# xt rows gathered in the node stage, and POOL's node-stage arithmetic given to DVE

### What does this kernel compute?

```python
# layer 1, per node (ft2: the attention-weighted sum over its edges)
rst = _layernorm(ft2 + feat, ln_g, ln_b)
h = rst @ W1 + b1
h = jnp.where(h > 0, h, alpha * h)
ffn = h @ W2 + b2
rst = _layernorm(rst + ffn, ln_g, ln_b)
x = x + rst
# layer 2
h = jnp.maximum(_layernorm(x, axis=-1), 0.0)
xt = jnp.matmul(h, weight).reshape(-1, heads, out_ch)
row, col = src, dst
alpha_l = jnp.einsum('ehd,hd->eh', xt[row], attn_l)
alpha_r = jnp.einsum('ehd,hd->eh', xt[col], attn_r)
alpha = jax.nn.softmax(jax.nn.leaky_relu(alpha_l + alpha_r, 0.01), axis=1)
tmp = jnp.einsum('nh,nhd->nd', alpha[:n], xt[col[:n]])
x = x + jnp.broadcast_to(tmp[:, None, :], (n, heads, out_ch)).reshape(n, -1)
# inputs: src random in 0..6249; dst = sort(int(6250 * u ** 2)), u uniform in 0..1, 200000 of them
```

### Which lines change?

- The gathers of xt rows by `dst` leave the output stage. POOL issues them in the node stage. Gather t waits until as many tiles are stored as the largest `dst` of tile t needs (`need`, worked out on DVE from the last `dst` of each tile; SyncE counts stored tiles in `xt_stored`).
- A DMA fills all of `xt_tab` with zeros at the start of the node stage, and the first store waits for it.
- POOL's six tensor operations per tile are gone. DVE's two normalising operations become centring with gain (subtract mean, times gain), followed by a second fused one (times 1/std, plus shift); `rst + b2` and `y + x` also run on DVE.
- The output stage gathers only al rows, and waits for the xt rows by part.

```diff
@@ -30,6 +30,9 @@
 LOADS = 4
 PER = (NT - 1) // LOADS
 EPS = 1e-5
+ROUND = 1.5 * 2.0 ** 23
+PER_PART = 7
+PARTS = -(-NT // PER_PART)
 SCALE = 1.0 / 16.0
 
 
@@ -734,6 +739,9 @@
     stA, stC, stD = take([P, 6]), take([P, 6]), take([P, 6])
     mvA, mvC, mvD = take([P, 2]), take([P, 2]), take([P, 2])
     sdA, sdC, sdD, eps = take([P, 1]), take([P, 1]), take([P, 1]), take([P, 1])
+    zero = take([P, F + H])
+    c.xg = take([P, NT, F + H])
+    c.after = at
     assert at <= 52600, at
     ps = T.psum
     rstT_ps, h2T_ps = ps[:, 0, 0:F], ps[:, 4, 0:F]
...
@@ -779,6 +789,9 @@
 
         @block.sync
         def _(sp):
+            sp.dma_start(last_dst[0:1, 0:NT - 1], T.dst[0:(NT - 1) * P].rearrange("(t p) -> t p", p=P)[:, P - 1:P].rearrange("t p -> p t"),
+                         allow_slow_non_contiguous=True).then_inc(last_in, 16)
+            sp.dma_start(last_dst[0:1, NT - 1:NT], T.dst[N - 1:N].unsqueeze(0)).then_inc(last_in, 16)
             for tile, src in ((w1, T.W1.rearrange("(k p) n -> p k n", p=P)), (w2, T.W2.rearrange("(k p) n -> p k n", p=P)),
                               (wx[:, :, 0:F], T.weight.rearrange("(k p) n -> p k n", p=P)),
                               (att[:, 0, :], T.attn_r.rearrange("h d -> (h d)").partition_broadcast(P)),
@@ -800,25 +813,44 @@
             sp.dma_start(c.edge_src, T.src[0:NT * P].rearrange("(t p) -> p t", p=P), allow_slow_non_contiguous=True).then_inc(idx_in, 16)
             sp.dma_start(c.edge_dst, T.dst[0:NT * P].rearrange("(t p) -> p t", p=P), allow_slow_non_contiguous=True).then_inc(idx_in, 16)
 
+
+            sp.wait_ge(x_clear, 2)
+            sp.dma_start(T.xt_tab.rearrange("(t p) f -> p t f", p=P), bcast(zero.unsqueeze(1), 1, NT)).then_inc(xt_zero, 16)
+
             def body(j, b, turn):
                 if window(j, -2):
                     sp.wait_ge(summed, j + 1)
                     load_h(j + 2, b)
                 if window(j, 2):
-                    sp.wait_ge(x_clear, 1)
                     wait(sp, x2_ready, j - 3)
                     load_x(j - 2, b)
                 if window(j, 4):
+                    if isinstance(j, int) and j == 4:
+                        sp.wait_ge(xt_zero, 16)
                     sp.wait_ge(xt_ready, j - 3)
                     store(j - 4, b)
+                if window(j, 5):
+
+                    sp.wait_ge(xt_out[1 - b], 32 * (turn - 2 + b))
+                    sp.sem_inc(xt_stored, 1)
 
             def store(t, b):
                 sp.dma_start(T.xt_tab[bass.ds(t * P, P), :], xt[:, b, 0:F + H]).then_inc(xt_out[b], 16)
                 sp.dma_start(T.al_tab[bass.ds(t * P, P), :], xt[:, b, F + H:F + 2 * H]).then_inc(xt_out[b], 16)
             loop(sp, body)
-            sp.wait_ge(idx_in, 32)
-            sp.wait_ge(xt_out[0], 32 * (NT // 2 + 1))
-            sp.wait_ge(xt_out[1], 32 * (NT // 2))
+            sp.wait_ge(xt_stored, NT)
+
+        @block.gpsimd
+        def _(pool):
+
+            pool.wait_ge(idx_in, 32)
+            pool.wait_ge(need_ready, 1)
+            for t in range(NT):
+                tiles = pool.value_load(need[0:1, t:t + 1], min_val=1, max_val=NT)
+                pool.wait_ge(xt_stored, tiles)
+                pool.sem_inc(gather_begins, 1)
+                pool.indirect_dma_start(out=c.xg[:, t, :], out_offset=None, in_=T.xt_tab[:, :],
+                                        in_offset=bass.IndirectOffsetOnAxis(ap=c.edge_dst[:, t:t + 1], axis=0)).then_inc(c.xg_in[t // PER_PART], 16)
 
         @block.vector
         def _(v):
@@ -829,6 +861,7 @@
                 ins.then_inc(setup, 1)
                 v.wait_ge(setup, done[0])
             nc.vector.memset(xin[:, :, :], 0.0).then_inc(x_clear, 1)
+            nc.vector.memset(zero, 0.0).then_inc(x_clear, 1)
 
             link(nc.vector.tensor_scalar(rden, acc4[:, 0:NT, :, D], 1.0e-30, None, ALU.max))
             link(nc.vector.reciprocal(rden, rden))
@@ -842,6 +875,14 @@
                     link(nc.vector.tensor_tensor(attw, wx[:, k, 0:F], att[:, d, :], ALU.mult))
                     link(nc.vector.tensor_reduce(wx[:, k, F + d * H:F + (d + 1) * H], attw.rearrange("p (h d) -> p h d", h=H), AX, ALU.add))
 
+
+            v.wait_ge(last_in, 32)
+            link(nc.vector.tensor_copy(last_f, last_dst))
+            link(nc.vector.tensor_scalar(last_f, last_f, 0.5, 1.0 / P, ALU.add, ALU.mult))
+            link(nc.vector.tensor_scalar(last_f, last_f, 0.5, ROUND, ALU.add, ALU.add))
+            link(nc.vector.tensor_scalar(last_f, last_f, ROUND, None, ALU.subtract))
+            nc.vector.tensor_copy(need, last_f).then_inc(need_ready, 1)
+
             def average(st, mv, st_sem, var_sem, t):
                 v.wait_ge(st_sem, t + 1)
                 v.sem_inc(stats_begun, 1)
@@ -853,10 +894,9 @@
 
             def body(j, b, turn):
                 a, hidden, c2, d1 = window(j, 0), window(j, 1), window(j, 3), window(j, 4)
-                ra, yc = r[:, b, :], y[:, 1 - b, :]
+                ra, yc, ro = r[:, b, :], y[:, 1 - b, :], rst[:, b, :]
 
                 if a:
-                    wait(v, rst_ready, j - 1)
                     nc.vector.tensor_tensor(ra.rearrange("p (h d) -> p h d", h=H),
                                             acc4[:, bass.ds(j, 1), :, 0:D].rearrange("p a h d -> p (a h) d"),
                                             bcast(rden[:, bass.ds(j, 1), :].rearrange("p a h -> p (a h)").unsqueeze(2), 2, D),
@@ -864,7 +904,6 @@
                 if c2:
                     v.wait_ge(rb_ready, j - 2)
                     v.wait_ge(ffn_mm, j - 2)
-                    wait(v, x2_ready, j - 4)
                     nc.vector.tensor_tensor(yc, ffn_ps, tile_of(accF[:, :, 0:F], j - 3), ALU.add).then_inc(y_ready, 1)
                 if a:
                     v.wait_ge(scaled, j + 1)
@@ -889,20 +928,33 @@
                 if d1:
                     average(stD, mvD, st_D, var_D, j - 4)
                 if c2:
+                    v.wait_ge(var_C, j - 2)
+                    nc.vector.scalar_tensor_tensor(yc, yc, mvC[:, 0:1], gain, ALU.subtract, ALU.mult).then_inc(y_centred, 1)
+                if a:
+                    v.wait_ge(var_A, j + 1)
+                    nc.vector.scalar_tensor_tensor(ra, ra, mvA[:, 0:1], gain, ALU.subtract, ALU.mult).then_inc(rst_centred, 1)
+                if c2:
                     invert(sdC, std_C, inv_C, j - 3)
                 if a:
                     invert(sdA, std_A, inv_A, j)
-                if c2:
-                    v.wait_ge(inv_C, j - 2)
-                    nc.vector.tensor_scalar(yc, yc, mvC[:, 0:1], sdC[:, 0:1], ALU.subtract, ALU.mult).then_inc(y_normed, 1)
-                if a:
-                    v.wait_ge(inv_A, j + 1)
-                    nc.vector.tensor_scalar(ra, ra, mvA[:, 0:1], sdA[:, 0:1], ALU.subtract, ALU.mult).then_inc(r_normed, 1)
                 if d1:
                     invert(sdD, std_D, inv_D, j - 4)
+                if a:
+                    v.wait_ge(rst_centred, j + 1)
+                    v.wait_ge(inv_A, j + 1)
+                    wait(v, rstT_mm, j - 1)
+                    nc.vector.scalar_tensor_tensor(ro, ra, sdA[:, 0:1], shift, ALU.mult, ALU.add).then_inc(rst_ready, 1)
+                if c2:
+                    v.wait_ge(y_centred, j - 2)
+                    v.wait_ge(inv_C, j - 2)
+                    nc.vector.scalar_tensor_tensor(yc, yc, sdC[:, 0:1], shift, ALU.mult, ALU.add).then_inc(y_shift, 1)
+                if d1:
                     v.wait_ge(inv_D, j - 3)
                     wait(v, h2T_mm, j - 4)
                     nc.vector.tensor_scalar(z, x2, mvD[:, 0:1], sdD[:, 0:1], ALU.subtract, ALU.mult).then_inc(z_ready, 1)
+                if a:
+                    v.wait_ge(rst_ready, j + 1)
+                    nc.vector.tensor_tensor(tile_of(accF[:, :, 0:F], j), ro, b2, ALU.add).then_inc(rb_ready, 1)
                 if hidden:
 
                     wait(v, ffn_mm, j - 2)
@@ -910,37 +962,11 @@
                         v.wait_ge(halves, KH * (j - 1) + k + 1)
                         nc.vector.scalar_tensor_tensor(hid[:, 1 - b, k, :], below[:, k, :], slope[:, k:k + 1], above[:, k, :],
                                                        ALU.mult, ALU.add).then_inc(hid_ready, 1)
+                if c2:
+                    v.wait_ge(y_shift, j - 2)
+                    v.wait_ge(x_in[1 - b], 16 * (turn - 1 + b))
+                    nc.vector.tensor_tensor(tile_of(accF[:, :, 0:F], j - 3), yc, xin[:, 1 - b, :], ALU.add).then_inc(x2_ready, 1)
             loop(v, body)
-
-        @block.gpsimd
-        def _(pool):
-            pool.wait_ge(w_in, 16 * 10)
-
-            def body(j, b, turn):
-                a, c2 = window(j, 0), window(j, 3)
-                ra, yc, ro = r[:, b, :], y[:, 1 - b, :], rst[:, b, :]
-
-                if c2:
-                    pool.wait_ge(y_normed, j - 2)
-                    nc.gpsimd.tensor_tensor(yc, yc, gain, ALU.mult).then_inc(y_gain, 1)
-                if a:
```

(55 more changed lines are left out.)

### Where does the old version spend its time?

One profiled execution on the slowest core, in us unless ns is written; L12 is line 12 of the kernel. 1 busy time (PEld: TensorE's weight loads), 2 busy tenths in 40 slices (PEclk: granted clock), 3 DMA queues, 4 the chain that ended last, 5 costly groups with the idle time before them and its releaser, 6 DMA issues. The chain is left out here.

```text
span 3431.7 us, 82092 instructions
## 1 busy us (share of the span) xinstructions
PE 3148.6 (92%) x18201; PEld 2594.0 (76%) x18202; DVE 2875.6 (84%) x8905; ACT 2692.6 (78%) x9968; POOL 2064.4 (60%) x2159
## 2 busy tenths in 40 slices
PE   4989999999999999999999999999999987999910
PEld 2658888888888888888888888888888867999800
DVE  5349999988989898998989898899989877999923
ACT  1349998989989998988999999899999975777700
POOL 0046666666666666666666666666666643444466
PEclk7989999999999999999999999999999988999955
DMA  6357767776767766776667676777667752111134
GB/s 189 140 159 205 200 204 202 202 203 201 205 199 205 201 205 199 201 203 201 204 203 204 201 205 201 203 202 203 203 202 206 202 160 43 48 46 46 44 65 93
DMA packets 358981, 592.80 MB, mean 173 GB/s; under 512 B 130136, under 2 KB 238294, under 8 KB 358774
## 3 DMA queue, kind: packets, MB, share of 16 engines
q0 software_dynamic: 144400, 467.07, 45.7%
q1 hardware_dynamic: 208234, 119.00, 13.9%
q10 hardware_dynamic: 6316, 6.40, 0.6%
HBM read 556.37 MB, written 35.89 MB: 173 GB/s over the span
## 5 line engine op out<-in xcount | busy, mean ns | idle before, releaser
L527 POOL DMA_INDIRECT arena<-kv_tab,arena x1756 | 1747.5, 995 | 858.2 <-issue 551.3
L633 ACT ACTIVATE arena<-arena 128x64 f32<-128x64 f32 x7024 | 1767.9, 335 | 0.0
L657 PE MATMUL psum<-arena 128*128 128x260 f32 x3512 | 1050.1, 408 | 0.0
L647 PE MATMUL psum<-arena 128*128 x3512 | 875.8, 392 | 10.8 <-ACT arena L616 10.8
L647 PEld LDWEIGHTS psum<-arena 128*128 128x128 f32 x3512 | 634.7, 191 | 86.2 <-issue 12.4
L548 DVE TENSOR_TENSOR arena<-arena,psum 128x1024 f32<-128x1024 f32 x439 | 536.1, 1221 | 142.5 <-DMA arena<-kv_tab,arena 136.4
L657 PEld LDWEIGHTS psum<-arena 128*128 128x128 f32 x3512 | 566.0, 191 | 63.7 <-issue 0.6
L588 DVE TENSOR_REDUCE arena<-arena 128x16 f32<-128x1024 f32 x439 | 532.5, 1213 | 0.0
L677 PEld LDWEIGHTS psum<-arena 128*128 128x128 f32 x3512 | 435.4, 192 | 115.4 <-DVE arena L584 95.0
L557 DVE SCALAR_TENSOR_TENSOR arena<-arena,psum 128x65 f32 x1756 | 484.7, 277 | 4.8 <-PE psum L657 4.6
L669 PEld LDWEIGHTS psum<-arena 128*128 128x128 f32 x3512 | 459.2, 191 | 30.1 <-DVE arena L543 1.4
(11 more groups left out here) (137 smaller groups left out, 2906.6 us busy)
## 6 DMA issues: line engine op xcount, KB each, us to landing
arena<-dst_pad SPq DMA_DIRECT2D x439, 128.0 KB
arena<-kv_tab,arena POOLq DMA_INDIRECT x1756
kv_tab<-arena SPq DMA_DIRECT2D x49, 256.0 KB, 2.0
arena<-meta_tab SPq DMA_DIRECT2D x439, 6.0 KB
arena<-flag_tab SPq DMA_DIRECT2D x439, 8.0 KB
xt_tab<-arena SPq DMA_DIRECT2D x49, 130.0 KB, 1.8
h_tab<-arena SPq DMA_DIRECT2D x49, 128.0 KB, 1.8
arena<-h_tab SPq DMA_DIRECT2D x49, 128.0 KB, 3.6
```

The costliest lines, as they stand in the source:

```text
L527: pool.indirect_dma_start(out=kv[:, u, g, :], out_offset=None, in_=T.kv_tab[:, :], in_offset=bass.IndirectOffsetOnAxis(ap=meta[:, u, g:g + ...
L633: m = nc.scalar.activation(pv[:, u, g, h, 0:D], kv[:, u, g, F + h * D:F + (h + 1) * D], ACT.Copy, scale=pv[:, u, g, h, D:W])
L647: m = nc.tensor.matmul(qe[u % 2][:, g, :], hot_w[:, u, g * P:(g + 1) * P], qw, start=True, stop=True)
L657: m = nc.tensor.matmul(sums[su % 2], hot_e[:, su, g, :], pv[:, su, g, :, :].rearrange("p h w -> p (h w)"), start=(g == 0), stop=(g == G - 1))
```

### How long did it take before?

| | before |
|---|---|
| time, median of 3 runs | 3439.61 us (3434.62 to 3441.18) |
| span of the profiled execution | 3431.7 us |
| busy share PE / DVE / ACT / POOL | 92% / 84% / 78% / 60% |
| POOL's chain at the end (gathers of the output stage) | 3% of the span |
| first and last gather of the output stage begin | 3278.20, 3413.83 us |
| DVE busy per 100 us, steady node stage | 96.1 us |
| POOL busy per 100 us, steady node stage | 48.1 us |
| ScalarE busy per 100 us, steady node stage | 72.7 us |
| TensorE busy per 100 us, steady node stage | 100.0 us, granted clock 1.00 |

### What happened to the run time?

Faster: a run takes 0.65% less time than it did.

| | before | after |
|---|---|---|
| time, median | 3440.39 us (4 runs, 3434.62 to 3441.84) | 3418.01 us (4 runs, 3413.37 to 3422.38) |
| ratio | | 0.9935, 95% interval 0.9921 to 0.9949 |
| profiled execution, time | 3434.62 us | 3419.38 us |
| its span | 3431.7 us | 3417.3 us |
| first gather of the output stage begins | 3278.20 us | 3323.87 us |

The kernel became 22 us faster. The two profiled executions differ by 15 us only: that of before is the fastest of its four runs, 5.8 us under their median. The profile is therefore used for the stages, not for the sum.

A forecast was written before the change was run, and what follows sets the result against it. The prediction took TensorE to pace the node stage and POOL's 98 gathers the output stage; -61 + 23 + 13 = -25 us, less a little for the drain and new waits, gave 3417 us, range 3396 to 3442.

The forecast's parts named there:

- Output stage: Output stage: 49 xt gathers leave POOL, 46.3 us plus 14.9 us of gaps before them, about 61 us less.
- Zero fill at the start of the node stage: Node stage start: 6.5 MB fill takes 19 us ahead of the third h load, wanted at 2855.70, landing near 2867.
- the entry of 13: Node stage start: the 11 us delay of the third h load, rounded up to 13 us in the sum.
- Steady part of the node stage: Node stage, DVE: added operations delay z for TensorE's transpose, 0.5 us per tile, 23 us over 46 tiles.
- the 0.33 forecast: Node stage, DVE: rst and y_shift ahead of z cost about 0.33 us each, under their 0.41 us duration.
- The slack taken off: Node stage: z ends 0.40 us before TensorE takes it up, deducted from about 1.0 us added per tile.
- the addition of x: Node stage, DVE: x2, between the last hidden operation and the next tile's first, costs about 0.33 us.
- POOL has the time for them: Node stage: each moved gather should be free to start once tile 0 is stored, and POOL has time.
- The small destinations: Node stage: the first 6,250 sorted destinations are very small node numbers, so gathers need only tile 0 stored.

### Why was the prediction right in its sum and where it was wrong?

The main cause of the measured outcome: the output stage is bound by POOL issuing gathers, and 49 of its 98 left it. That stage shrank from 153.5 to 93.4 us, and with the gathers kept there and only the arithmetic moved to DVE, the kernel took 3457 us, 39 us more than the changed one (3418.0). Some 40 us of the 60 are paid in the node stage: 10 us for the fill of the gathered table with zeros, 3 us in the set-up, 14 us for the burst of gathers, 13 us for the place of z in DVE's order.

**Output stage, forecast 61 us less.** Right: 60.1 us less in the profiles. The 46.3 us of the xt gathers and the 14.9 us of gaps before them lay wholly on the path, and nothing else took their place there: DVE's work per part, under 8 us, fits within the 10.7 us of seven gathers.

**Zero fill at the start of the node stage, forecast 11 us of waiting, entered as 13.** The forecast was that the third load of features (h) stands behind the fill on SyncE's queue. The mechanism and the 11 us were right: DVE waited 10.7 us for that load, and the first five bodies took 9.7 us more. The fill landed 20.6 us behind the index loads ahead of it, forecast 19. With the fill issued in the first stage the wait was gone. Taking it away there was worth nothing to the total, as the DMA engines were wanted in the first stage too, and the stages before the node stage ran 7 to 10 us longer. That the entry of 13 meets the 12.8 us measured up to body 5 is luck: the other 3.1 us are set-up ahead of the bodies, for which the forecast had no term. They stayed with the fill moved away (20.30 us of set-up) and all but went in the kernel that has neither the fill nor the two small loads and five DVE operations that work out when each gather may start (17.96 us, against 17.22 before the change). The Trainium skill, page "DMA: Bandwidth & Descriptors", section "Queues, rings and completion order", says that each DMA engine takes the descriptors of one issuer's ring in order. By that, a small load behind a large fill waits for the fill; the trace agrees: the fill, issued at 2846.2 us, landed 26.1 us later at 2872.3, and the h load issued behind it at 2850.5 landed at 2872.6.

**Steady part of the node stage, forecast 0.5 us per tile, 23 us.** The mechanism (z comes late for TensorE) was right and the size was off: tiles stand 8.68 us apart instead of 8.37, 0.3 us, and with the arithmetic moved alone the whole loop took 13.5 us more. z did come 0.65 to 0.83 us later in its body, as the two fused operations ahead of it cost 0.40 us from start to start rather than the 0.33 forecast. Two terms of the sum were off the other way. The slack taken off was 0.40 us, read from one body; the next body had 0.62 us, and the two alternate. And 0.33 us was charged for the addition of x at the end of the body, while the last hidden product just ahead of it was assumed unchanged. In the trace the time from ScalarE's last activation to the next body's first operation, which holds both, went from 0.62 and 0.77 us in turn to 0.64 and 0.81: by at most 0.04 us. So the addition came almost free. On average z came 0.74 us later, of which 0.42 us went into the slack, and that leaves the 0.3 us. In the trace only every second body has TensorE waiting for z in its matmul row (distances of 8.53 and 8.83 us in turn); in the other, it starts 0.05 us after z is ready. With z put ahead of two of the new operations, tiles went back to 8.37 us and the kernel to 3408 us, which shows that it was z's place and not DVE's load.

**The step that failed: "POOL has the time for them".** The forecast put the gathers in the node stage at no cost because POOL was free. POOL was, but the DMA engines were not looked at. The gathers go out as a burst, 49 in 62 us, since all of them need only the first tile. They filled the engines (the gathers' queue alone took 71% of their time), loads of x that landed in 3.5 us before took 10.7 us and at worst 22.6, and DVE stood 12.2 and 1.7 us. One gather per tile brought the bodies concerned from 75.1 to 60.9 us, so the burst costs 14 us. It does so because of the rows: the first 6,250 destinations, in sorted order, name only seven rows. When the same burst read rows spread over a second table, a packet took 205 ns instead of 345, and the kernel 3405.5 us with no such wait. When it read that second table, which nothing stores to meanwhile, at the seven rows, the waits were back and it took 3421.6 us. The small destinations, which the prediction counted as an advantage, are also what makes the gathers slow. The Trainium skill, page "DMA: Bandwidth & Descriptors", section "Rules for kernel authors", says that DMAs of SyncE, ScalarE and GpSimd run on the same 16 engines and interleave; here SyncE's loads slowed from 3.5 to 10.7 us under POOL's gathers, which agrees.

So the total of 3418 us against 3417 forecast is in good part luck, two errors that cancel: the steady term was about 10 us too large, and the 14 us of the burst were missing.

**What stays open.** The stages ahead of the node stage, whose instructions are the same, ended at 2822.7 us in the profile of before and between 2826.8 and 2831.3 in six of the seven others (the seventh, 2835.3, has the zero fill in them). The profile of before is of that kernel's fastest run, so chance may be all of it; with one profile of before this can't be settled. The medians of the timed runs differ by 22.4 us and the two profiles by 14.4, so the sum of the stages is known to some 8 us only. The gain of pacing, and of moving the fill, is smaller than the spread of the runs, and why a burst of reads at seven rows is slow was not looked into.

### What carries over to other kernels?

Work moved to an idle engine is not free if it goes through something shared: look at the DMA engines' share and at the time that the neighbouring loads have before their use, and at how many of the moved transfers become ready at once. A burst of gathers whose indices name few rows can take more DMA time than one of the same size at many rows. And when an engine takes over work in a software pipeline, order its operations by who waits for them: here the place of one instruction was worth 11 us over 36 tiles, with no instruction less.

### What was not expected of the hardware?

- An indirect gather of 128 rows of 1,040 bytes slows down when the indices name only seven rows: 345 ns per packet of 2.8 KB against 205 ns at spread rows, landing after 9.8 against 3.7 us in a burst. Issued one per 8.7 us, gathers at the seven rows also landed after 3.7 us, at 216 ns per packet: in these runs the cost shows only in the burst.
- DVE's operations grew shorter when POOL stopped its tensor work. The hidden product (128x128, scalar_tensor_tensor) took 591 ns on average beside it and 349 ns without, z (128x256, tensor_scalar) 537 and 408 ns. The trace of the kernel before has both in one body: POOL's last operation of the body ended at 3011.63 us; the first three hidden products, from 3008.40 on, took 2.01 us together, and the one at 3012.24 took 0.34 us. DVE, with four more operations per tile, was busy 89.9 us of 100 instead of 96.1, and 92.1 us with z moved, at the same 8.37 us per tile as before. Its busy share before overstated how full it was.
- 6.5 MB of zeros written from one 1 KB row per partition took 26.1 us to land, and the h load issued 4.3 us after it landed only 0.3 us behind it, 22.1 us after its own issue, where such loads landed in 3.6 us later in the kernel before.
